# Column sums by accumulating transfers instead of GpSimd additions, biases by 512-column products, and a new placement of all steps

**Profile.** The page is one execution under the profiler, slowest core; times in us unless marked ns, Lnnn a source line. Parts: engine busy times, 40 slices in busy tenths (PEclk is TensorE's granted clock), DMA queues, the critical chain, the costliest instruction groups (busy, mean ns, idle before and its releaser), DMA issues.

```text
span 1624.3 us, 20018 instructions
## 1 busy us (share of the span) xinstructions
PE 1414.3 (87%) x7234; PEld 1137.3 (70%) x7234; DVE 1064.4 (66%) x2244; ACT 820.1 (50%) x1328; POOL 408.2 (25%) x361
## 2 busy tenths in 40 slices
PE   2866997999989997989989998899979999899936
PEld 1655776876777776876767777777768767777626
DVE  7355657676686657767686766767586766855255
ACT  3323347554484546653475545744465534845245
POOL 5101323123331243113330234213331233301010
PEclk8988898999999999999999999999999999999967
DMA  5001310125012230124111240223201250111202
GB/s 220 1 0 66 134 48 27 52 72 188 1 55 83 88 114 10 57 85 156 33 40 50 78 171 1 66 72 132 70 14 52 85 182 7 40 59 53 71 13 66
DMA packets 45380, 114.04 MB, mean 70 GB/s; under 512 B 3680, under 2 KB 20192, under 8 KB 45152
## 3 DMA queue, kind: packets, MB, share of 16 engines
q1 hardware_dynamic: 45280, 112.75, 20.9%
HBM read 108.54 MB, written 4.19 MB: 69 GB/s over the span
## 4 chain that ended last, share of the span: by engine, by line
PE 61%; DVE 14%; ACT 10%; POOL 9%; issue 4%; DMA 1%; SPq 0%; DVEq 0%; ACTq 0%; POOLq 0%
PE acc_q L1095 7%; PE acc_p L924 6%; PE acc_p L926 6%; PE acc_p L925 6%; PE tr_q L924 5%; PE tr_q L925 5%; PE tr_q L926 5%; PE acc_q L1170 4%; POOL dacc L432 3%; PE tr_q L933 3%; DVE ub L784 3%; POOL rr L438 2%; PE tr_q L1088 2%; ACT ta L508 2%; PE tr_p L933 2%
## 5 line engine op out<-in xcount | busy, mean ns | idle before, releaser
L924 PE MATMUL acc_p<-adj_hi,y_lo 128*128 128x512 f32 x512 | 206.6, 404 | 34.3 <-DVE adj_lo L758 30.7
L848 DVE TENSOR_TENSOR a_f<-a_f,row_in 128x512 f32<-128x512 f32 x128 | 141.8, 1121 | 117.6 <-ACT a_f L593 117.4
L926 PE MATMUL acc_p<-adj_hi,y_hi 128*128 128x512 f32 x512 | 202.3, 395 | 0.0
L925 PE MATMUL acc_p<-adj_lo,y_hi 128*128 128x512 f32 x512 | 202.2, 395 | 0.0
L593 ACT ACTIVATE a_f<-tr_q 128x512 f32<-128x512 f32 x128 | 76.4, 597 | 187.4 <-PE tr_q L1088 187.4
L432 POOL TENSOR_TENSOR dacc<-dacc,adj_in 128x1024 f32<-128x1024 f32 x48 | 129.4, 2696 | 142.2 <-DMA adj_in<-in_adj_t 137.5
L422 POOL TENSOR_TENSOR rstd<-ve,halves 128x4 f32<-128x4 f32 x64 | 77.3, 1207 | 300.6 <-DVE ve L734 300.6
L924 PE MATMUL tr_q<-c_hi,w_lo 128*128 128x512 f32 x272 | 144.1, 530 | 0.0
L1170 PE MATMUL acc_q<-h,pt 128*128 128x128 f32 x1024 | 139.6, 283 | 3.0 <-DVE xb L913 3.0
L924 PEld LDWEIGHTS acc_p<-adj_hi,y_lo 128*128 128x128 f32 x512 | 97.8, 191 | 56.5 <-issue 18.4
L1170 PEld LDWEIGHTS acc_q<-h,pt 128*128 128x128 f32 x1024 | 130.6, 199 | 4.4 <-DVE xb L913 3.2
(11 more groups left out here) (233 smaller groups left out, 3314.9 us busy)
## 6 DMA issues: line engine op xcount, KB each, us to landing
adj_in<-in_adj_t SPq DMA_DIRECT2D x64, 512.0 KB, 5.8
row_in<-in_adj_t SPq DMA_DIRECT2D x64, 512.0 KB, 3.6
row_in<-in_adj SPq DMA_DIRECT2D x64, 512.0 KB, 3.5
xb<-in_x SPq DMA_DIRECT2D x8, 512.0 KB, 6.0
out<-xb SPq DMA_DIRECT2D x16, 256.0 KB, 2.4
stage_w<-in_wpack SPq DMA_DIRECT2D x1, 2112.0 KB, 11.1
stage_c<-in_cpack SPq DMA_DIRECT2D x1, 832.0 KB, 7.0
w<-in_vpack SPq DMA_DIRECT2D x1, 320.0 KB, 16.4
```

The lines of the kernel that those rows point to most:

```text
L848: dve.tensor_tensor(a_f[:, s % SLOTS, :], a_f[:, s % SLOTS, :], row_in[:, slot, fs(s % 2)], ALU.mult).then_inc(a_m_ok.sem, 1)
L924: pe.matmul(dst, l_lo, r_hi, start=first, stop=False)
L925: pe.matmul(dst, l_hi, r_lo, start=False, stop=False)
L926: return pe.matmul(dst, l_hi, r_hi, start=False, stop=last)
```

**Old kernel.**

| What | Value |
|---|---|
| median time of 3 runs | 1627.15 us |
| profiled execution: own time, span | 1626.09 us, 1624.3 us |
| mean granted TensorE clock | 0.944 |
| TensorE products busy | 1414.3 us (87%) |
| TensorE weight loads busy | 1137.3 us (70%) |
| VectorE busy | 1064.4 us (66%) |
| ScalarE busy | 820.1 us (50%) |
| GpSimd busy | 408.2 us (25%) |
| `adj_in` transfers (SyncE issues them) | 64 of 512 KB, median 5.8 us from issue to landing |
| moved by DMA | 114.04 MB, 20.9% of 16 engines |

**Computes.**

```python
def relu_ln(x): return jnp.maximum(_layernorm(x, axis=-1), 0.0)

# layer 0 (p_prod0 ... p_x1): aggregate, MLP with an RMS norm; b2 is the bias of its end
agg = epsilon * h + einsum('bnm,bmd->bnd', adj, h)
z   = einsum('bnd,dh->bnh', agg, W1) + b1
x  += einsum('bnh,hd->bnd', silu(rmsnorm(z) * rms_weight), W2) + b2
# layer 1 (p_prod, p_hop, p_out): three hops with a row-normalised matrix
adj_norm = adj / (adj.sum(axis=2, keepdims=True) + EPS)      # the degrees
out = conv_w[0]*c0 + conv_w[1]*c1 + conv_w[2]*c2 + conv_w[3]*c3   # c(k+1) = adj_norm @ c(k)
x  += leaky_relu(out + conv_b)
# layer 2 (q_s ... q_x3): convolutions, a GRU, and messages through exp(-dist)*adj; b_msg is a bias
msg = relu(h @ w_msg.T + b_msg)
# layer 3 (q_rep ... q_out): attention; it uses the same degrees, with 0 replaced by 1
deg = adj.sum(axis=-1, keepdims=True)
```

**Patch.** The additions into `dacc` leave GpSimd. They become eight transfers for each graph, issued by GpSimd as steps of their own (`p_dacc`), straight from the matrix in HBM: the first writes `dacc`, each later one adds to it, and each waits for the one before to land. VectorE's `adj_lo` no longer waits for the sums. `p_deg` moves from before the MLP to behind its end. The bias products of `p_w2` and `q_msg` cover 512 columns at once, where each 128-column block had its own. `WHEN` is new in all its entries; the places of the steps that the text speaks of are given under the diff.

```diff
@@ -56,13 +56,13 @@
 
 def order():
 
-    p = [("p_load",)] + [("p_fetch", k) for k in range(NB)]
+    p = [("p_load",)] + [("p_fetch", k) for k in range(NB)] + [("p_dacc", k) for k in range(NB)]
     p += [("p_ln", 0, f, t) for t in range(3) for f in range(2)] + [("p_setup", 0)]
     for k in range(NB + 1):
         p += [("p_adj", k)] if k < NB else []
         p += [("p_prod0", k - 1)] if k > 0 else []
         p += [("p_eps",)] if k == 5 else []
-    p += [("p_agg", 0), ("p_agg", 1), ("p_deg",)]
+    p += [("p_agg", 0), ("p_agg", 1)]
     for s in range(NB + 5):
         p += [("p_turn", s - 4)] if 0 <= s - 4 < NB else []
         p += [("p_w2", s - 5)] if 0 <= s - 5 < NB else []
@@ -71,7 +71,7 @@
         p += [("p_gate", s - 2)] if 0 <= s - 2 < NB else []
         p += [("p_z", s)] if s < NB else []
         p += [("p_sq", s - 1)] if 0 <= s - 1 < NB else []
-    p += [("p_x1", 1), ("p_setup", 1)]
+    p += [("p_x1", 1), ("p_deg",), ("p_setup", 1)]
     p += [("p_ln", 1, f, t) for t in range(3) for f in range(2)]
     for h in range(1, HOPS + 1):
         p += [("p_prod", h, 0, 0), ("p_prod", h, 1, 0), ("p_prod", h, 0, 1), ("p_hop", h, 0, 0), ("p_prod", h, 1, 1),
@@ -128,22 +128,23 @@
 
 ROUND = 400
 WHEN = [
...
@@ -318,7 +319,7 @@
         LN = [dict(stats=sig(f"ln{i}_stats", 2), mean=sig(f"ln{i}_mean", 2), var=sig(f"ln{i}_var", 2),
                    rstd=sig(f"ln{i}_rstd", 2), scaled=sig(f"ln{i}_scaled", 2)) for i in range(4)]
         h1_ok = sig("h1_ok", 2)
-        adj_hi_ok = sig("adj_hi_ok", NB); adj_lo_ok = sig("adj_lo_ok", NB); deg_added = sig("deg_added", NB)
+        adj_hi_ok = sig("adj_hi_ok", NB); adj_lo_ok = sig("adj_lo_ok", NB); deg_added = sig("deg_added", 16 * NB)
 
         Y_H0, Y_AGG, Y_W3H, Y_HOP1, Y_HOP2 = range(0, 10, 2)
         y_hi_ok = sig("y_hi_ok", 10); y_lo_ok = sig("y_lo_ok", 10)
@@ -421,15 +422,15 @@
                     pool.wait_ge(*LN[i]["var"].at(b, f + 1))
                     pool.tensor_tensor(rstd[g][:, hb(f)], ve[g][:, hb(f)], halves[:, hb(f)], ALU.pow).then_inc(LN[i]["rstd"].sem, 1)
 
-            def p_adj(b, k):
-                pool.wait_ge(*adj_got[k].at(b, 16))
-                if k == 1:
+            def p_dacc(b, k):
+
+                if k == 0:
                     pool.wait_ge(*deg_summed.at(b, 0))
                     pool.wait_ge(*yt_turned.at(b, 0))
-                    pool.tensor_tensor(dacc[:, :], adj_in[:, 0, :], adj_in[:, 1, :], ALU.add).then_inc(deg_added.sem, 2)
-                if k > 1:
-                    pool.wait_ge(*deg_added.at(b, k))
-                    pool.tensor_tensor(dacc[:, :], dacc[:, :], adj_in[:, k, :], ALU.add).then_inc(deg_added.sem, 1)
+                    pool.dma_start(dacc[:, :], adj_t[b, 0:P, :]).then_inc(deg_added.sem, 16)
+                else:
+                    pool.wait_ge(*deg_added.at(b, 16 * k))
+                    pool.dma_start(dacc[:, :], adj_t[b, k * P:(k + 1) * P, :], accum_op=ALU.add).then_inc(deg_added.sem, 16)
 
             def p_sq(b, j):
                 pool.wait_ge(*ms_ok.at(b, j + 1))
@@ -460,7 +461,7 @@
                     pool.wait_ge(*em_ok.at(b, i + 1))
                     pool.tensor_tensor(nmax[:, i:i + 1], em[:, i:i + 1], minus[:, :], ALU.mult).then_inc(nmax_ok.sem, 1)
 
-            walk(pool, dict(p_setup=p_setup, p_ln=ln, q_ln=ln, p_adj=p_adj, p_sq=p_sq, q_conv1=q_conv1, q_ht32=q_ht32,
+            walk(pool, dict(p_setup=p_setup, p_ln=ln, q_ln=ln, p_dacc=p_dacc, p_sq=p_sq, q_conv1=q_conv1, q_ht32=q_ht32,
                             q_gru=q_gru, q_att=q_att))
 
         @block.scalar
@@ -754,7 +755,6 @@
 
             def p_adj(b, k):
                 dve.wait_ge(*adj_hi_ok.at(b, k + 1))
-                dve.wait_ge(*deg_added.at(b, max(k + 1, 2)))
                 dve.tensor_tensor(adj_lo[:, k, :], adj_in[:, k, :], adj_hi[:, k, :], ALU.subtract).then_inc(adj_lo_ok.sem, 1)
 
             def p_deg(b):
@@ -963,8 +963,8 @@
             def p_deg(b):
                 if b == 0:
                     pe.wait_ge(pool_const.sem, 4)
-                pe.wait_ge(*deg_added.at(b, NB))
-                pe.wait_ge(*yt_ok.at(b, 0))
+                pe.wait_ge(*deg_added.at(b, 16 * NB))
+                pe.wait_ge(*u_ok.at(b, NB))
                 for j in range(NB):
                     last = pe.matmul(tr_p[:, 1, j:j + 1], dacc[:, ks(j)], one[:, 0:1], start=True, stop=True)
                 last.then_inc(deg_summed.sem, 1)
@@ -974,8 +974,8 @@
                     pe.wait_ge(act_const.sem, 1)
                 if j % HB == 0:
                     pe.wait_ge(*y_lo_ok.at(b, Y_AGG + j // HB + 1))
-                if j == 1:
-                    pe.wait_ge(*deg_ch.at(b, 1))
+                if j == 0:
+                    pe.wait_ge(*yt_ok.at(b, 0))
                 if j >= 2:
                     pe.wait_ge(*u_ok.at(b, j - 1))
                 dst = tr_p[:, j % 2, :]
@@ -997,10 +997,12 @@
                 pe.wait_ge(*st_ok.at(b, j + 1))
                 if j == HB:
                     pe.wait_ge(*x1_ok.at(b, 1))
+                if j % HB == 0:
+                    pe.matmul(by_block(acc_p[:, 1, :]), row1[:, :], brow[:, 1:2, :].to_broadcast([P, HB, P]), start=True, stop=False)
                 dst = acc_p[:, 1, ks(j % HB)]
-                pe.matmul(dst, row1[:, :], brow[:, 1, :], start=True, stop=False)
                 for c in range(HC):
-                    last = pe.matmul(dst, st[:, j % 2, c, :], w_32[:, V_MLP2 + c, :], start=False, stop=c == HC - 1)
+                    last = pe.matmul(dst, st[:, j % 2, c, :], w_32[:, V_MLP2 + c, :], start=False,
+                                     stop=c == HC - 1 and j % HB == HB - 1)
                 last.then_inc(w2_done.sem, 1)
 
             def p_prod(b, h, f, part):
@@ -1022,7 +1024,7 @@
                 if t == 1:
                     pe.wait_ge(*hop_copied.at(b, 2 * (h - 1) + f + 1))
                     if h == 1:
-                        pe.wait_ge(*u_ok.at(b, NB - 1 + f))
+                        pe.wait_ge(*(u_ok.at(b, NB - 1) if f == 0 else deg_ch.at(b, 1)))
                     turn(tr_p[:, f, :], ta, f * HB).then_inc(hop_turned.sem, 1)
 
             def p_out(b, f, t):
@@ -1072,10 +1074,11 @@
             def q_msg(b, f, t):
                 if t == 0:
                     pe.wait_ge(*(l32_ok.at(b, 2) if f == 0 else msg_ok.at(b, 1)))
+                    pe.matmul(by_block(early[1]), row1[:, :], brow[:, 0:1, :].to_broadcast([P, HB, P]), start=True, stop=False)
                     for j in range(HB):
                         k = f * HB + j
-                        pe.matmul(early[1][:, ks(j)], row1[:, :], brow[:, 0, :], start=True, stop=False)
-                        last = three(early[1][:, ks(j)], ht_hi[:, ks(k)], ht_lo[:, ks(k)], w_hi[:, W_MSG, :], w_lo[:, W_MSG, :], False, True)
+                        last = three(early[1][:, ks(j)], ht_hi[:, ks(k)], ht_lo[:, ks(k)], w_hi[:, W_MSG, :], w_lo[:, W_MSG, :],
+                                     False, j == HB - 1)
                     last.then_inc(msg_done.sem, 1)
 
             def q_ker(b, s):
```

**Predicted.** The prediction took the MLP's stretch of a round to be bound by the chain through four engines, not by TensorE. Its terms summed as 1627 - 21 - 8 - 1 + 7 = 1604 us, range 1578 to 1638 us.

**After the run.** The edit saved 2.2% of the run time.

The changed kernel takes 1591.89 us in the median against 1626.46 us, a ratio of 0.9782 (95% interval 0.9769 to 0.9795), 34.6 us less. One of its four runs took 2306.77 us at a granted clock of 0.575 where the others had 0.96; that run is in the median, which would be 1590.13 us without it, and not in the ratio. The profiled execution took 1593.64 us, with a span of 1591.8 us.

What follows compares the result with a forecast made beforehand.

Steps and rivals of the forecast that it cites:

- The additions stand in the chain to the gates: Middle: two additions of 2.37 and 3.45 us lead over adj_lo to the GRU's gates; 3 us in each of 7 rounds, 21 us gained.
- The start gains 8 us: Start: TensorE waited 30.7 us for adj_lo, three times; blocks still must arrive beside as many adding transfers, so 8 us gained.
- The biases bring 1 us: Bias products: eight pieces of 0.06 us become two of 0.23 us, about 1 us gained in all.
- Issuing the transfers costs 7 us: GpSimd issues eight transfers a round, three between the p_sq steps in the MLP's chain: 1 us a round, 7 us lost.
- The way to a slower end: Adding transfers take about twice 5.8 us, GpSimd waits in order, p_sq steps stall some 5 us a round: 1644 us.

**Why the time came out near the forecast, by other terms than the forecast's.**

The forecast was 1604 us, faster by 23 us, in a range of 1578 to 1638 us. The kernel took 1591.89 us against 1626.46 us, 34.6 us less. Direction and range held. The terms did not.

**The main cause.** The three parts of the run, cut where VectorE starts the GRU's last step for the first and for the last time, gained 11.3 us at the start, 17.7 us in the middle and 3.5 us in the tail of the profiled executions.

At the start GpSimd's additions were the price. In the kernel before, the chain of waits (start, us, and what) runs through five of them, and TensorE was busy for only 5.0 of the 18.0 us from 17.7 to 35.7 us:

```profile
17.68 2.81 POOL dacc L432
...
28.99 2.88 POOL dacc L432
...
32.33 3.37 DVE adj_lo L758
...
35.74 0.80 PE acc_p L924
```

In the middle TensorE's idle time did not shrink (111.6 to 112.9 us); its busy time fell by 19.0 us, and by an estimate most of that is its clock. By the clock records of the traces it was busy at 1.2 GHz for 80.3 us there before and for 43.9 us after. Products of 512 columns start 0.43 us apart at a granted clock of 0.50 and 0.23 us apart at 1.00 (838 to 842 us of the run with the additions back at the new places), so 36.4 us less at 1.2 GHz are worth an estimated 17 us.

By parts of the change, each measured as the difference of two runs, the gain has three terms and one price:

- Taking GpSimd's additions out at the old places: 16.5 us. In the profiled executions nearly all of it lies in the start of the program (235.7 to 219.4 us).
- The new places, with everything else of the change in: 16.2 us in the medians. In the profiled executions it is 11.3 us, of which 9.5 us lie in the middle (1307.8 to 1298.3 us).
- Bias products of 512 columns: 8.2 us.
- The adding transfers themselves: 6.0 us back, mostly in the start.

The sum, 16.5 + 16.2 + 8.2 - 6.0 = 34.9 us, meets the measured 34.6 us, but it proves little. The last three terms are uncertain by some 3 us each. The first two and the 1.9 us between the kernel without additions (1609.58 us) and the changed kernel at the old places (1607.68 us) make up the whole by construction; what is tested is only that 8.2 - 6.0 = 2.2 us is near these 1.9 us. The parts are not independent either: with the additions, and VectorE's wait for them, back on GpSimd at the new places the kernel took 1690.89 us. Freeing GpSimd and `adj_lo` of the sums is what lets the steps stand where they now stand.

**Step by step.**

- *The additions stand in the chain to the gates; half of VectorE's wait of 6 us a round comes back, 21 us.* This step failed. With the additions out and the old places kept, the middle took 1316.6 us against 1316.0 us. The chain of waits followed a tight path through two additions of 2.37 and 3.45 us, but TensorE was busy without a gap while they ran, as the first columns of the busy times from 787.5 to 800 us show (12.50 of 12.50 us; the additions ran from 791.1 to 797.0 us). Behind it the waits stayed: from 780 to 975 us TensorE's two longest, for the MLP's tiles `ub` and `st`, add up to 2.7 and 2.3 us before and to 2.6 and 2.3 us without the additions. A piece on the chain is worth only what the next tightest path is shorter, and here that was nothing. The granted clock agrees with no gain: the stretches at 1.2 GHz in the middle add up to 85.2 us in the kernel before and to 98.6 us in the run without additions, by the traces' clock records.

```profile
787.50:800.00 12.50, 12.50 (x68) 10.67 (x67) 5.41 (x7) 4.73 (x7) 7.10 (x3) 1.00 0.00 0
```

- *The start gains 8 us.* Undersized. Without the additions it gained 16.3 us; the transfers took 7.3 us back at the new places, the wide bias products brought 2.9 us, and 11.3 us were left. Beside the adding transfers one weight transfer took 15.82 us, where it took 11.45 us in the changed kernel without them, and TensorE's first product of the matrix came at 24.00 us instead of 19.57 us.
- *The biases bring 1 us.* Mis-sized: 8.2 us. The forecast priced a short product by its piece of 0.06 us in the chain of waits, which is only the end that sticks out behind its neighbours. In the timeline short products start 0.11 us apart, and the wide one moves the next start by 0.23 us, so sixteen of 0.11 against four of 0.23 us a round is 0.84 us. The middle gained 4.1 us, 0.6 us a round, and the start 2.9 us; the tail has no bias product in it, so the 1.9 us by which it differed are not theirs.
- *Issuing the transfers costs 7 us, in the MLP's chain.* The size was near (6.0 us) by luck, as the place was wrong: GpSimd's issue of an adding transfer takes 0.87 us, yet the middle lost 1.5 us to all the transfers and the start 7.3 us.
- *The new places* had no term in the sum, and were worth 16.2 us. They made up for the 21 us that did not come; that the forecast ended near the time is luck to that extent.
- *The way to a slower end, transfers of twice 5.8 us that stall the MLP,* did not come: they landed in 5.6 us in the median, 10.3 us at most. GpSimd did wait 109.2 us for the transfer before, but without any transfer the middle was only 1.5 us shorter. The Trainium skill, in "DMA: Bandwidth & Descriptors", section "Anatomy of one DMA — SWDGE (gpsimd) path", fits a transfer issued from GpSimd by 2.0 us plus its bytes at 436 GB/s, an estimate of 3.2 us for 512 KB. The trace's shortest is 3.7 us and its median 5.6 us, so here the measurement decides.

**What stays open.** What raised the clock in the middle was not isolated. TensorE was busy at 1.2 GHz for 80.3 us there in the kernel before, 90.0 us with the additions alone left out, 57.9 us with the whole change at the old places, and 43.9 us in the changed kernel; with its bias products by block again it is 45.1 us, and without the transfers 40.5 us. So neither the transfers nor the biases account for it at the new places. The move of `p_deg` was not timed alone. When only the places changed, TensorE's idle time fell by 6.8 us and the stretches at 1.2 GHz from 72.7 to 48.1 us. The clock fell, for one, at 809 us of the changed kernel, after TensorE had been busy for 1.07 of the 3 us before; fewer such gaps would fit the gain, but no run held the clock fixed.

**What to carry to other kernels.**

Before paying for a piece of the chain of waits, look whether the engine that bounds the kernel has other work while the piece runs; if it has, the piece may be worth nothing until the order of steps is changed with it. Here the same additions cost 16 us at the start, where TensorE had little else to do, and nothing in the middle. If that engine's busy time shrinks more than its work, look at its granted clock. Price short products by the distance between their starts in a timeline, not by the piece that the chain shows. When a reduction moves off an engine, time the removal alone, the new carrier alone and the new order alone, since each can hide the others.

**What the runs showed of the hardware.**

In these traces VectorE and GpSimd hold each other up when both work on two operands from SBUF. In the kernel before, five products of VectorE with the matrix rows took 11.50 us while GpSimd added beside them:

```profile
754.49 10.76 POOL L432 TENSOR_TENSOR dacc<-dacc,adj_in 128x1024 f32<-128x1024 f32 x4 [17.48 <-DMA adj_in<-in_adj_t]
```

```profile
754.91 11.50 DVE L848 TENSOR_TENSOR a_f<-a_f,row_in 128x512 f32<-128x512 f32 x5 [1.79 <-ACT a_f L593]
```

That is 2.30 us each. Over the whole run the product's mean fell from 1121 ns to 692 ns in the changed kernel. It is 692 ns as well in the two runs whose additions stay on GpSimd but come at other times:

```profile
L848 DVE TENSOR_TENSOR a_f<-a_f,row_in 128x512 f32<-128x512 f32 x128 | 88.6, 692 | 185.2 <-ACT a_f L594 185.2
```

The same products then waited longer for ScalarE (117.6 to 185.2 us of idle time ahead of them), and with only the additions left out the middle took 1316.6 us against 1316.0 us, so this speed alone bought no time there. Where VectorE's wait for the sums was taken away and the additions kept, subtractions went from 1.23 to 3.36 us each and the kernel lost 47 us. The Trainium skill, in "SBUF — State Buffer", section "Who interferes with whom", says that a VectorE instruction with two SBUF inputs contends with a GpSimd instruction that reads SBUF, and calls the ports that they share an exclusive lock. The trace agrees: four additions and four subtractions side by side took 13.7 us, and one after another, at the 2.37 and 1.23 us that one takes alone, they would take an estimated 14.4 us. With the sums made by adding transfers no `adj_lo` took more than 1.55 us, where the longest took 3.40 us in the kernel before.
